# Layer 1 expert tiles of two 256-slot pieces with an expert each, on one core

## The diff under test

A tile keeps its 512 slots, but it is now two pieces of 256 slots, and each piece has an expert of its own. Runs of slots are padded to 256, which makes 106 pieces in 53 tiles. Each up matmul becomes two of 256 columns, and the tokens, token numbers and down weights of a tile are loaded in two parts each. The elementwise work of a tile keeps its shapes. The number of full turns of the ring of four falls from 14 to 13, and one tile is left over. Layer 0 has one piece in a tile, as before.

```diff
+    subs = 1
...
-        self.tiles = (TOKENS * TOPK + experts * (slots - 1)) // slots
+        self.sub = slots // self.subs
+        self.tiles = -(-((TOKENS * TOPK + experts * (self.sub - 1)) // self.sub) // self.subs)
+        self.pieces = self.tiles * self.subs
...
-        self.cap_tiles = -(-TOKENS // slots) + 2
-        self.cap = self.cap_tiles * slots
+        self.cap_tiles = -(-TOKENS // self.sub) + 2
+        self.cap = self.cap_tiles * self.sub
...
+    subs = 2
...
-        TILEF = sb("TILEF", [P, max(l.tiles for l in LAYERS)])
+        TILEF = sb("TILEF", [P, max(l.pieces for l in LAYERS)])
-        EOT = sb("EOT", [P, max(l.tiles for l in LAYERS)], I32)
-        ROT = sb("ROT", [P, max(l.tiles for l in LAYERS)], I32)
+        EOT = sb("EOT", [P, max(l.pieces for l in LAYERS)], I32)
+        ROT = sb("ROT", [P, max(l.pieces for l in LAYERS)], I32)
-        RB = {l.tag: [FB[:, v * l.res:(v + 1) * l.res] for v in range(l.ring)] for l in LAYERS}
+        RB = {l.tag: [FB[:, v * l.res:(v + 1) * l.res] for v in range(l.ring * l.subs)] for l in LAYERS}
...
-            n = 32 if l is L0 else 48
+            n = 32 if l is L0 else 48 * l.subs
...
-                zeros = ZEROS[:, 0:l.QS * WORDS]
+                zeros = ZEROS[:, 0:l.sub // P * WORDS]
                 for e in range(l.E):
                     row = sp.value_load(ZROW[0:1, e:e + 1], min_val=e * l.cap, max_val=e * l.cap + TOKENS)
-                    sp.dma_start(scr[t][bass.ds(row, l.S), :].rearrange("(p q) w -> p (q w)", p=P), zeros)\
+                    sp.dma_start(scr[t][bass.ds(row, l.sub), :].rearrange("(p q) w -> p (q w)", p=P), zeros)\
...
-                ids_v = scr[t].rearrange("(i q p) w -> i p q w", p=P, q=l.QS)
+                ids_v = scr[t].rearrange("(i q p) w -> i p q w", p=P, q=l.sub // P)
...
                 def find(i):
-                    return sp.value_load(ROT[0:1, bass.ds(i, 1)], min_val=0, max_val=l.E * l.cap_tiles - 1)
-
-                def load_rows(place, v):
-                    if l is L1:
-                        sp.dma_start_transpose(XSW[v].rearrange("p (o s) -> p o s", o=1),
-                                               tokens_v[bass.ds(place * l.S, l.S), 0:2 * C]).then_inc(sem(f"{t}_loaded{v}"), 16)
-                        sp.dma_start(IDS[:, v * l.QS:(v + 1) * l.QS],
-                                     ids_v[bass.ds(place, 1), :, :, C:C + 1].rearrange("i p q w -> (i p) (q w)"),
-                                     allow_slow_non_contiguous=True).then_inc(sem(f"{t}_loaded{v}"), 16)
-                        return
-                    sp.dma_start(RIN[t][v], rows_v[bass.ds(place, 1), :, :, :].rearrange("i p q w -> (i p) q w"))\
-                        .then_inc(sem(f"{t}_loaded{v}"), 16)
-
-                def load_weights(place, v):
-                    sp.dma_start(RB[t][v], RES[:, bass.ds((place // l.cap_tiles) * l.res, l.res)])\
-                        .then_inc(sem(f"{t}_loaded{v}"), 16)
+                    return [sp.value_load(ROT[0:1, bass.ds(l.subs * i + u, 1)], min_val=0, max_val=l.E * l.cap_tiles - 1)
+                            for u in range(l.subs)]
+
+                def load_rows(places, v):
+                    for u, place in enumerate(places):
+                        if l is L1:
+                            at = XSW[v][:, u * l.sub:(u + 1) * l.sub]
+                            n = l.sub // P
+                            sp.dma_start_transpose(at.rearrange("p (o s) -> p o s", o=1),
+                                                   tokens_v[bass.ds(place * l.sub, l.sub), 0:2 * C])\
+                                .then_inc(sem(f"{t}_loaded{v}"), 16)
+                            sp.dma_start(IDS[:, v * l.QS + u * n:v * l.QS + (u + 1) * n],
+                                         ids_v[bass.ds(place, 1), :, :, C:C + 1].rearrange("i p q w -> (i p) (q w)"),
+                                         allow_slow_non_contiguous=True).then_inc(sem(f"{t}_loaded{v}"), 16)
+                        else:
+                            sp.dma_start(RIN[t][v], rows_v[bass.ds(place, 1), :, :, :].rearrange("i p q w -> (i p) q w"))\
+                                .then_inc(sem(f"{t}_loaded{v}"), 16)
+
+                def load_weights(places, v):
+                    for u, place in enumerate(places):
+                        sp.dma_start(RB[t][v * l.subs + u], RES[:, bass.ds((place // l.cap_tiles) * l.res, l.res)])\
+                            .then_inc(sem(f"{t}_loaded{v}"), 16)
...
                     for h, n in enumerate(chunks(p, w)):
-                        for part in range(2):
-                            m = pe.matmul(duo[up_place(v, p, w)][:, h * l.S:(h + 1) * l.S],
-                                          WSTK[:, bass.ds(e * l.stk + (2 * n + part) * P, P)],
-                                          XSW[v], start=(part == 0), stop=(part == 1))
+                        for u in range(l.subs):
+                            mine = slice(u * l.sub, (u + 1) * l.sub)
+                            for part in range(2):
+                                m = pe.matmul(duo[up_place(v, p, w)][:, h * l.S:(h + 1) * l.S][:, mine],
+                                              WSTK[:, bass.ds(e[u] * l.stk + (2 * n + part) * P, P)],
+                                              XSW[v][:, mine], start=(part == 0), stop=(part == 1))
...
-                        w = RB[t][v][0:r, k * C:(k + 1) * C].bitcast(F16)
                         for q in range(l.QS):
+                            w = RB[t][v * l.subs + q * P // l.sub][0:r, k * C:(k + 1) * C].bitcast(F16)
                             at = slice(h * l.S + q * P, h * l.S + (q + 1) * P)
                             for part in ((HHW,) if last else (HHW, HLOW)):
                                 m = pe.matmul(ps[6 + v % 2][:, q * P:(q + 1) * P], part[p][0:r, at], w,
...
                 def expert(i):
-                    return pe.value_load(EOT[0:1, bass.ds(i, 1)], min_val=0, max_val=l.E - 1)
+                    return [pe.value_load(EOT[0:1, bass.ds(l.subs * i + u, 1)], min_val=0, max_val=l.E - 1) for u in range(l.subs)]
...
-                link(dve.tensor_scalar(EXPI[:, 0:E], til, float(l.S - 1), None, ALU.add))
-                link(dve.tensor_scalar(EXPI[:, 0:E], EXPI[:, 0:E], l.S.bit_length() - 1, None, ALU.logical_shift_right))
+                link(dve.tensor_scalar(EXPI[:, 0:E], til, float(l.sub - 1), None, ALU.add))
+                link(dve.tensor_scalar(EXPI[:, 0:E], EXPI[:, 0:E], l.sub.bit_length() - 1, None, ALU.logical_shift_right))
...
-                link(dve.tensor_tensor(cmp_, ends, TILEF[:, 0:l.tiles].rearrange("p (i o) -> p i o", o=1).to_broadcast([P, l.tiles, E]),
+                link(dve.tensor_tensor(cmp_, ends, TILEF[:, 0:l.pieces].rearrange("p (i o) -> p i o", o=1).to_broadcast([P, l.pieces, E]),
                                        ALU.is_le))
                 link(dve.tensor_reduce(own, cmp_, AX.X, ALU.add))
                 link(dve.tensor_tensor(cmp_, cmp_, ends, ALU.mult))
...
-                link(dve.tensor_scalar(EOT[:, 0:l.tiles], own, float(E - 1), None, ALU.min))
+                link(dve.tensor_scalar(EOT[:, 0:l.pieces], own, float(E - 1), None, ALU.min))
...
```

More of the change, by code:

```diff
@@ L469, in _ @@
                 sp.wait_ge(sem("consts_ready"), 1)
-                zeros = ZEROS[:, 0:l.QS * WORDS]
+                zeros = ZEROS[:, 0:l.sub // P * WORDS]
                 for e in range(l.E):
                     row = sp.value_load(ZROW[0:1, e:e + 1], min_val=e * l.cap, max_val=e * l.cap + TOKENS)
-                    sp.dma_start(scr[t][bass.ds(row, l.S), :].rearrange("(p q) w -> p (q w)", p=P), zeros)\
+                    sp.dma_start(scr[t][bass.ds(row, l.sub), :].rearrange("(p q) w -> p (q w)", p=P), zeros)\
                         .then_inc(sem(t + "_padded"), 16)
-                sp.dma_start(scr[t][l.rows - l.S:l.rows, :].rearrange("(p q) w -> p (q w)", p=P), zeros)\
+                sp.dma_start(scr[t][l.rows - l.sub:l.rows, :].rearrange("(p q) w -> p (q w)", p=P), zeros)\
                     .then_inc(sem(t + "_padded"), 16)
@@ L1734, in route @@
                 link(dve.tensor_tensor_scan(end, one, til, 0.0, ALU.mult, ALU.add))
-                ends = end.rearrange("p (o e) -> p o e", o=1).to_broadcast([P, l.tiles, E])
-                cmp_ = A[:, 0:E * l.tiles].rearrange("p (i e) -> p i e", e=E)
-                own, start = (A[:, EMAX * l.tiles + k * l.tiles:EMAX * l.tiles + (k + 1) * l.tiles] for k in range(2))
-                link(dve.tensor_tensor(cmp_, ends, TILEF[:, 0:l.tiles].rearrange("p (i o) -> p i o", o=1).to_broadcast([P, l.tiles, E]),
+                ends = end.rearrange("p (o e) -> p o e", o=1).to_broadcast([P, l.pieces, E])
+                cmp_ = A[:, 0:E * l.pieces].rearrange("p (i e) -> p i e", e=E)
+                own, start = (A[:, EMAX * l.pieces + k * l.pieces:EMAX * l.pieces + (k + 1) * l.pieces] for k in range(2))
```

(7 more changed lines are left out.)

## What the kernel has to compute

```python
def _L1_ffn_ref(x, router_w, w1, w2, w3):
    N_EXPERTS = 8
    TOP_K = 2
    B, T, C = x.shape
    flat = x.reshape(-1, C)
    logits = flat @ router_w.T
    probs = jax.nn.softmax(logits, axis=-1)
    topk_probs, topk_idx = jax.lax.top_k(probs, TOP_K)
    topk_probs = topk_probs / (jnp.sum(topk_probs, axis=-1, keepdims=True) + 1e-09)
    onehot = jax.nn.one_hot(topk_idx, N_EXPERTS, dtype=flat.dtype)
    gates = jnp.einsum('nk,nke->ne', topk_probs, onehot)
    h1 = jnp.einsum('nc,ehc->neh', flat, w1)
    h3 = jnp.einsum('nc,ehc->neh', flat, w3)
    h = jax.nn.silu(h1) * h3
    y = jnp.einsum('neh,ech->nec', h, w2)
    out = jnp.einsum('ne,nec->nc', gates, y)
    return out.reshape(B, T, C)
```

## Baseline

| what | value |
|---|---|
| median of 3 runs | 1566.63 us (1565.05 to 1566.97) |
| time of the profiled execution | 1564.62 us |
| its span in the profile | 1562.9 us |
| up matmuls of layer 1 (L927), count | 1232 |
| first and last start of an up matmul | 1052.5 and 1504.4 us |
| PE busy | 961.0 us (61%) |
| DVE busy | 956.9 us (61%) |
| ACT busy | 718.7 us (46%) |
| POOL busy | 1076.5 us (69%) |
| mean granted TensorE clock over the span | 0.742 |

### Profiler output for the unedited kernel

One profiled execution on the slowest core, in us unless ns is written; L12 is line 12 of the kernel. 1 busy time (PEld: TensorE's weight loads), 2 busy tenths in 40 slices (PEclk: granted clock), 3 DMA queues, 4 the chain that ended last, 5 costly groups with the idle time before them and its releaser, 6 DMA issues.

```text
span 1562.9 us, 27351 instructions
## 1 busy us (share of the span) xinstructions
PE 961.0 (61%) x6672; PEld 595.5 (38%) x6673; DVE 956.9 (61%) x1715; ACT 718.7 (46%) x1165; POOL 1076.5 (69%) x1045
## 2 busy tenths in 40 slices
PE   7785344120066767762574642139999999999965
PEld 2343232020043433431353422135555555555545
DVE  4766766640055444442655554618989999999965
ACT  3331222130066555550222221358878888888840
POOL 5000777777657777776276777864888888888884
PEclk9797555555567555555887865559999999999988
DMA  4000000221122222222100004321222222222217
GB/s 92 4 0 0 22 25 25 54 65 30 31 61 71 63 64 63 64 59 106 62 26 22 26 25 97 92 52 32 55 53 56 54 57 54 59 57 58 59 18 247
DMA packets 156700, 84.42 MB, mean 54 GB/s; under 512 B 110671, under 2 KB 137868, under 8 KB 156653
## 3 DMA queue, kind: packets, MB, share of 16 engines
q1 hardware_dynamic: 127452, 51.00, 14.0%
q0 software_dynamic: 26944, 25.97, 5.4%
q10 hardware_dynamic: 2256, 6.87, 1.2%
HBM read 30.07 MB, written 33.33 MB: 41 GB/s over the span
## 4 chain that ended last, share of the span: by engine, by line
POOL 43%; issue 31%; PE 10%; DVE 7%; DMA 4%; SPq 2%; ACT 1%; POOLq 1%; ACTq 0%; DVEq 0%
POOL rows_ffn L592 23%; POOL y_ffn L615 16%; PE bank L764 4%; POOL A L341 3%; DMA y_ffn<-A,DIS 3%; DMA B<-y_ffn 1%; PE bank L1086 1%; PE bank L691 1%; SPq L498 1%; PE bank L697 1%; SPq L484 1%; PE bank L800 1%; SPq L494 1%; PE bank L927 0%; PE bank L705 0%
## 5 line engine op out<-in xcount | busy, mean ns | idle before, releaser
L592 POOL DMA_INDIRECT rows_ffn<-ROWS,IDX x392 | 400.5, 1022 | 289.6 <-DVE IDX L1698 168.5
L615 POOL DMA_INDIRECT y_ffn<-A,DIS x450 | 484.7, 1077 | 137.0 <-issue 101.8
L927 PE MATMUL bank<-RINS,WSTK 128*128 128x512 f16 x1232 | 304.8, 384 | 30.2 <-DMA IDS<-rows_ffn 15.7
L1299 ACT ACTIVATE B<-bank,SCL 128x1024 f32<-128x1024 f32 x168 | 187.1, 1114 | 81.7 <-PE bank L927 81.6
L947 PE MATMUL bank<-FB,A 128*128 128x128 f16 (+1 forms) x2464 | 167.5, 221 | 17.9 <-POOL A L341 17.9
L1305 ACT ACTIVATE A<-B 128x1024 f16<-128x1024 f32 x168 | 175.9, 1047 | 0.8 <-DVE B L1898 0.8
L947 PEld LDWEIGHTS bank<-FB,A 128*128 128x128 f16 (+1 forms) x2464 | 149.2, 98 | 70.2 <-POOL A L341 36.0
L927 PEld LDWEIGHTS bank<-RINS,WSTK 128*128 x1232 | 114.6, 98 | 149.2 <-issue 62.6
L341 DVE TENSOR_TENSOR A<-B,A 128x512 f16<-128x512 f32 x168 | 166.1, 989 | 3.5
L1892 DVE SCALAR_TENSOR_TENSOR B<-bank,SCL,B 128x1024 f32<-128x1024 f32 x112 | 143.8, 1284 | 38.7 <-ACT B L1299 26.1
L341 POOL TENSOR_TENSOR A<-B,A 128x512 f16<-128x512 f32 x112 | 132.3, 1181 | 28.1 <-DVE A L341 26.7
(11 more groups left out here) (254 smaller groups left out, 1580.1 us busy)
## 6 DMA issues: line engine op xcount, KB each, us to landing
FB<-RES SPq DMA_DIRECT2D x56, 192.0 KB, 2.2
RINS<-rows_ffn SPq DMA_DIRECT2D x113, 65.0 KB
y_ffn<-A,DIS POOLq DMA_INDIRECT x450, 2.2
rows_ffn<-ROWS,IDX POOLq DMA_INDIRECT x392, 2.2
A<-y_ffn SPq DMA_DIRECT2D x10, 512.0 KB, 9.8
B<-y_ffn ACTq DMA_DIRECT2D x10, 512.0 KB, 10.6
FB<-RES SPq DMA_DIRECT2D x113, 33.5 KB
X<-in_x SPq DMA_DIRECT2D x8, 392.0 KB, 9.6
```

The costliest lines, as they stand in the source:

```text
L592: pool.indirect_dma_start(scr[t], bass.IndirectOffsetOnAxis(ap=IDX[:, k, n:n + 1], axis=0), ROWS[:, n, :], None).then_inc(sem(f"{t}_dispat ...
L615: pool.indirect_dma_start(ybuf[t], bass.IndirectOffsetOnAxis(ap=DI[t][v][:, q:q + 1], axis=0), YG[t][v][:, q, :], None, bounds_check=TOPK ...
L927: m = pe.matmul(duo[up_place(v, p, w)][:, h * l.S:(h + 1) * l.S], WSTK[:, bass.ds(e * l.stk + (2 * n + part) * P, P)], XSW[v], start=(part ...
L1299: act.activation(SILW[b], duo[up_place(v, p, 0)], ACT.Silu, scale=SCL[:, 11:12]).then_inc(sem("silu"), 1)
```

## On the chip

The edit saved 0.62% of the run time.

| | before | after |
|---|---|---|
| median (4 runs each) | 1565.84 us | 1556.02 us (1555.26 to 1557.36) |
| ratio to before, 95% interval | | 0.9938 [0.9925, 0.9951] |
| span of the profiled execution | 1562.9 us | 1554.8 us |
| first silu of layer 1's experts | 1055.8 us | 1059.8 us |
| from the first silu to the last | 448.6 us | 436.8 us |

The kernel is 0.6% faster, 10 us where the forecast had 16. The three removed tiles should have shortened the stage by 24 us, and it is 12 us shorter. It also begins 4 us later. From 1200 to 1400 us the granted TensorE clock was 1.00 in both kernels, so the clock is not the reason.

What follows compares the result with a forecast made beforehand. The prediction took a loop of dependences of 8.06 us a tile, with no single engine full, as the bound. 1566.6 - 24 (three tiles) + 5 (split) + 3 (start) = 1550.6 us; predicted 1550 us, range 1540 to 1575.

Steps and rivals of the forecast that it cites:

- a loop of dependences: Layer 1's expert tiles: no single engine fills a tile's 8.06 us; ScalarE, VectorE and TensorE wait on each other in turn.
- 24 us for three tiles: Layer 1's expert stage: removing 3 of 56 tiles at 8.06 us each saves 24 us, all on the path.
- Predicted 108 ns each: Up matmuls split into 256 columns: 108 ns a piece if TensorE is limited by the columns.
- With the 46 ns of a register instruction that makes 102 ns, just under 108: Split up matmuls: 56 ns down-matmul spacing, weight load included, plus 46 ns stays under 108 ns, so the split is nearly free.
- The rival: Up matmuls: register instruction, weight load and matmul overlap badly, pace 125 ns, 29 us in 53 tiles, about 1575 us; slower: 0.21.
- The 5 us allowed for the split: Up matmuls in the loop: 3 ns for each of 32 a tile, 0.1 us a tile, 5 us in 53 tiles.
- 3 us for the start: Ahead of the first tile: longer routing tables and two transposes add an estimated 3 us.
- the margin of 6 ns a matmul: Split up matmuls: the gap between 102 ns and 108 ns, so small that 3 ns a matmul was allowed.
- Doubled DMA loads: Layer 1's tiles: twice as many loads per tile have over a tile of time and stay hidden.

## Review

### Why the prediction was right in sign and range, and which step failed

The main cause of the measured outcome: three tiles fewer save 24 us, and 12 of them are given back by TensorE's instruction sequencer, which has the register work of a second expert number to do in every tile. With 53 tiles of one expert each, and nothing else changed, the kernel took 1538.6 us against 1565.5 before, and its stage was 24.1 us shorter. With the pieces it took 1556.0 us, and the stage only 11.8 us shorter. With one expert number a tile for both pieces the changed kernel took 1544.4 us, and the stage was again 24.3 us shorter than before. That kernel has one register load a tile in the place of two and 22 register instructions in the place of 44; everything else that it executes is the same (a piece of another expert gets wrong up weights).

**What bounds a tile, and the price of three.** The prediction read 8.06 us a tile as a loop of dependences with the engines almost full, and 24 us for three tiles. Both held: 24.1 us was measured, and 8.06 us came back, in the mean, in every experiment in which the sequencer had room.

**The array is not slower by short matmuls.** Predicted 108 ns each, measured 109. This held; splitting the up matmuls in the kernel before, with one register load and 22 register instructions a tile as before, left it at 1565.2 us, ratio 1.0000 [0.9987, 1.0012]. The Trainium skill (TensorE: Matmul & The Clock Gate, "Wait — 56ns, not 53.3ns?") gives columns over 2.4 GHz plus about 2.5 ns for matmuls in a row, an estimate of 109 ns for 256 columns, and the trace agrees.

**"With the 46 ns of a register instruction that makes 102 ns, just under 108": this step failed.** It added the array's pace of a down matmul, 56 ns, to the duration of one register instruction. The sequencer is a stage of its own ahead of the array, and its pace is read from the starts of its instructions: 124 ns for a register instruction with its weight load and matmul, in the kernel before and in the changed one. The array then needs only 109 ns. With 44 register instructions in the place of 22, this work went from 2.7 to 5.5 us a tile.

**The second load of an expert number was not counted at all.** It is the term that was missing. It holds the sequencer for about 0.8 us. The two terms, and the control instructions of the loop, fill the 8.20 us of a tile; a turn of the loop adds its branch, 8.79 us, and the mean is 8.35 against 8.06. 44 tiles in TensorE's loop x 0.29 us = 13 us, near the 12.3 us by which the stage is longer than with 53 tiles of one expert. How the cost divides between the two terms was not measured. In the kernel before, a second load alone left 1565.1 us; a second load with the matmuls split and 44 register instructions took 1578.4 us. So the load alone costs nothing, and with the added register instructions it does. No kernel had 44 register instructions and one load: wherever both halves used the same register, one instruction served both (1232 for 2464 matmuls). An estimate from the full tiles is 8.20 - 0.8 = 7.4 us of sequencer work, and 8.79 - 0.8 = 8.0 us at a turn of the loop, both under 8.06, so the register instructions alone would have cost little or nothing. With the up addresses fixed, so that neither register instructions nor loads were left for them, the changed kernel took 1541.5 us.

**The rival was half right.** It named a pace of 125 ns, which is the sequencer's pace, but charged 17 ns for every one of 32 matmuls, 29 us in all; 12 us were lost. The sequencer runs ahead during bursts that need no register work, so inside a burst the matmuls still came 109 ns apart. What counts is the sequencer's sum over a whole tile against the period. The Trainium skill (Advanced Engine Details and Errata, "Sequencer Loop") says that engine instructions are pushed into a queue and wait there, and that others are read meanwhile. The trace agrees: in the changed kernel register instructions of an up burst start up to about 1.1 us before their matmuls.

**The 5 us allowed for the split, and 3 us for the start.** The sum had 5 us for the stage, where 12 were measured, for another reason than given: the margin of 6 ns a matmul was never what counted. That the total stayed inside the range is in this part luck. The start of the stage moved by 4.0 us in the profiled executions, where 3 us were forecast. The operations on the longer tables explain 1.9 us by their rows. The three traced kernels with the long tables began the silus at 1056.2 to 1061.1 us and the five with short ones at 1054.6 to 1055.9; what else delays them was not isolated. Doubled DMA loads stayed hidden, as predicted: with them, the changed kernel with one expert number a tile kept 8.06 us a tile.

### What to carry to other kernels

Before splitting instructions that take their address from a register, add up the sequencer's work for one period of the loop: spacing of register instructions from their starts and not their durations, whole register loads with the instructions around them, thresholds of semaphores and the branch. Compare that sum with the period, as for any engine; below the period it cost nothing here, above it the tile took as long as the sequencer's work. A gap in TensorE's timeline with a foreign engine as its releaser and "issue" in the wait list of the weight loads, at the same place in tile after tile (18 of 24 here), is a sign of it; the rows of the sequencer's own instructions settle it.

Count the register instructions in the trace of an experiment too. Two kernels here that were meant to keep 44 of them a tile had 22, as two matmuls with the same register and offset shared one.

### What the runs showed of the hardware

- A register load on TensorE's sequencer shows 0.30 us for itself and takes about 0.8 us with its register instructions and assertion. A register instruction of 46 ns together with one weight load and one matmul takes 124 ns.
- The idle time was put down to a VectorE operation 18 times in 24 tiles, while it ended when the sequencer handed out the matmul: in the tile shown the operation ended at 1307.27 us, the sequencer's register work at about 1307.35 us, and the matmuls began at 1307.54 us. In the kernel before they began at 1303.14 us, with that operation running from 1303.16 us.
- VectorE's subtraction over 128 x 1024 took 1643 ns in the mean before and 1240 ns after. Before the change GpSimd's subtraction ran at the start of it, in the changed order the two hardly overlap. That the overlap is the reason was not tested; a gain of time from it is not shown either; VectorE was busy 42 of 50 us in the changed kernel.
